# Decoder layer on one core: the attention's weights land and are split in another order

### Which function is being tuned?

```python
# x is (8, 256, 512) f32
x = x + attn(layernorm(x))
# attn, 16 heads of 32, h is the normalized x:
q = heads(h @ q_w.T + q_b)
k = heads(h @ k_w.T + k_b)
v = heads(h @ v_w.T + v_b)
qp, kp = elu(q) + 1.0, elu(k) + 1.0
kv = einsum('bhsd,bhse->bhde', kp, v)
z = einsum('bhsd,bhd->bhs', qp, kp.sum(axis=2))[..., None]
out = (einsum('bhsd,bhde->bhse', qp, kv) / (z + 1e-6)) @ o_w.T + o_b
x = x + xattn(ctx_2048, ctx_2048, layernorm(x), ssm_kernel, D, 8)
x = x + moe(layernorm(x))   # 16 experts, top 4, and a shared one
```

### What does the change do?

Q's weights are laid out in DRAM as four blocks of 128 output columns, loaded by four transfers, and split block by block: ScalarE makes a block's high half, VectorE its low half, and TensorE waits for a block's low half only before that block's matmuls of the first batch. The two tiles of the first batch are loaded by two transfers with a semaphore each. K's transfer is issued once the rows and the second block of Q have landed; V's and the second batch's rows follow, ahead of the bias rows, the masks, O's weights and O's bias. VectorE now makes K's and O's low halves too, instead of GpSimd. O's weights are split in the first batch's step: ScalarE's half behind the exponentials of K, VectorE's half between V's bias and the K-V mask.

```diff
@@ -207,19 +209,23 @@
             def load_w(i, w):
                 sp.dma_start(wstage[:, i], w.rearrange("(c p) n -> p c n", p=P)).then_inc(w_in[i], 16)
 
-            load_x(0, 1, 0)
+            sp.dma_start(X[:, 0], x[0, 0:P]).then_inc(x_first, 16)
+            sp.dma_start(X[:, 1], x[0, P:2 * P]).then_inc(x_in[0], 16)
             sp.dma_start(ident[:], c_ident).then_inc(x_in[0], 16)
-            load_w(0, qwT)
+            for c in range(DC):
+                sp.dma_start(wstage[:, 0, :, c * P:(c + 1) * P], qwT[c]).then_inc(wq_in[c], 16)
+            sp.wait_ge(x_in[0], 32)
+            sp.wait_ge(wq_in[1], 16)
             load_w(1, kwT)
-            sp.dma_start(qb[:], q_b).then_inc(consts_in, 16)
+            sp.dma_start(qb[:], q_b).then_inc(qb_in, 16)
+            load_w(2, vwT)
+            load_x(1, 2, 1)
             sp.dma_start(kb[:], bcast_rows(k_b)).then_inc(consts_in, 16)
             sp.dma_start(vb[:], bcast_rows(v_b)).then_inc(consts_in, 16)
-            sp.dma_start(ob[:], bcast_rows(o_b)).then_inc(consts_in, 16)
             sp.dma_start(block[:], c_block).then_inc(consts_in, 16)
             sp.dma_start(headm[:], c_head).then_inc(consts_in, 16)
-            load_w(2, vwT)
-            load_x(1, 2, 1)
             load_w(3, owT)
+            sp.dma_start(ob[:], bcast_rows(o_b)).then_inc(ob_in, 16)
 
 
             load_x(2, B, 2)
@@ -264,11 +270,7 @@
             nc.gpsimd.memset(v1[:, :, :, P:P + 1], 1.0).then_inc(memsets, 1)
             pool.wait_ge(memsets, 3)
             rstd(pool, 0, 0)
-            pool.wait_ge(w_hi, 2)
-            nc.gpsimd.tensor_tensor(WL[:, 1], wstage[:, 1], WH[:, 1].bitcast(F32), ALU.subtract).then_inc(ko_lo, 1)
             rstd(pool, 0, 1)
-            pool.wait_ge(w_hi, 4)
-            nc.gpsimd.tensor_tensor(WL[:, 3], wstage[:, 3], WH[:, 3].bitcast(F32), ALU.subtract).then_inc(ko_lo, 1)
             pool.wait_ge(ssm_in, 32)
             nc.gpsimd.tensor_tensor(kpad[:, P - 1:P], kpad[:, P - 1:P], dsk[:], ALU.add).then_inc(kpad_done, 1)
             wait_apart(pool, kpad_out, 16)
@@ -326,14 +328,19 @@
                 if not (isinstance(b, int) and b < 2):
                     qy_evac(b - 2)
                 k_evac(b)
-                if not first:
+                if first:
+                    split_hi(3)
+                else:
                     a_hi(b - 1)
                 if not last:
                     x_hi(b + 1)
 
-            split_hi(0)
+            for c in range(DC):
+                cols = slice(c * P, (c + 1) * P)
+                act.wait_ge(wq_in[c], 16)
+                act.activation(WH[:, 0, :, cols], wstage[:, 0, :, cols], ACT.Copy).then_inc(wq_hi, 1)
             x_hi(0)
-            for i in range(1, 4):
+            for i in range(1, 3):
                 split_hi(i)
             act.wait_ge(nqb_done, 1)
             step(0, first=True)
@@ -352,7 +359,10 @@
                 for t in range(TPB):
                     if ln == 0:
                         i = b if isinstance(b, int) and b < 2 else 2
-                        wait_apart(dve, x_in[i], 32 if i == 0 else 16)
+                        if i == 0 and t == 0:
+                            wait_apart(dve, x_first, 16)
+                        else:
+                            wait_apart(dve, x_in[i], 32 if i == 0 else 16)
                     else:
                         wait_apart(dve, x1_done, TPB * b + t + 1)
                     dve.bn_stats(stt[ln][:, t], X[:, TPB * b + t]).then_inc(bn[ln], 1)
@@ -445,12 +455,17 @@
                 qp(b)
                 if not last:
                     ln_norm(0, b + 1)
+                if first:
+                    dve.wait_ge(consts_in, 16 * 4)
                 k_bias(b)
                 if not first:
                     a_lo(b - 1)
                 k_phi(b)
                 v_bias(b)
-                if not first:
+                if first:
+                    w_lo_part(3)
+                    dve.wait_ge(ob_in, 16)
+                else:
                     x_add(b - 1)
                 kv_mask(b)
                 if not last:
@@ -461,15 +476,23 @@
                         att_norm(b)
                     ln_norm(1, b - 1)
 
+            def wq_lo_part(c):
+                cols = slice(c * P, (c + 1) * P)
+                dve.wait_ge(wq_hi, c + 1)
+                dve.tensor_tensor(WL[:, 0, :, cols], wstage[:, 0, :, cols], WH[:, 0, :, cols].bitcast(F32), ALU.subtract
+                                  ).then_inc(wq_lo, 1)
+
+            def w_lo_part(i):
+                dve.wait_ge(w_hi, i)
+                dve.tensor_tensor(WL[:, i], wstage[:, i], WH[:, i].bitcast(F32), ALU.subtract).then_inc(w_lo, 1)
+
             ln_stats(0, 0)
             ln_norm(0, 0)
-            def w_lo_part(i):
-                dve.wait_ge(w_hi, i + 1)
-                dve.tensor_tensor(WL[:, i], wstage[:, i], WH[:, i].bitcast(F32), ALU.subtract).then_inc(w_lo, 1)
-
-            w_lo_part(0)
+            for c in range(DC):
+                wq_lo_part(c)
             x_lo(0)
-            dve.wait_ge(consts_in, 16 * 6)
+            w_lo_part(1)
+            dve.wait_ge(qb_in, 16)
             dve.tensor_scalar(nqb[:], qb[:], -1.0, None, ALU.mult).then_inc(nqb_done, 1)
             w_lo_part(2)
             dve.wait_ge(memsets, 3)
@@ -512,8 +535,11 @@
             def qproj(b):
                 pe.wait_ge(xT_hi, TPB * (b + 1))
                 pe.wait_ge(xT_lo, TPB * (b + 1))
-                pe.wait_ge(kv_done, 4 * b)
+                if not (isinstance(b, int) and b == 0):
+                    pe.wait_ge(kv_done, 4 * b)
                 for c in range(DC):
+                    if isinstance(b, int) and b == 0:
+                        pe.wait_ge(wq_lo, c + 1)
                     o = PS[:, 4 + c // 2, (c % 2) * S:(c % 2 + 1) * S]
                     for hc in range(DC):
                         w = (0, hc, slice(c * P, (c + 1) * P))
@@ -572,7 +598,7 @@
                 qproj(b)
                 if not (isinstance(b, int) and b < 2):
                     t2(b - 2)
-                pe.wait_ge(ko_lo, 1)
+                pe.wait_ge(w_lo, 1)
                 pe.wait_ge(at_done, 2 * TPB * b)
                 token_proj(1, xTh, xTl, 0, k_ps)
                 if not first:
@@ -580,7 +606,7 @@
                 pe.wait_ge(w_lo, 2)
                 token_proj(2, xTh, xTl, 2, v_ps)
                 if not first:
-                    pe.wait_ge(ko_lo, 2)
+                    pe.wait_ge(w_lo, 3)
                     oproj(b - 1)
                 kv(b)
                 if not last:
@@ -589,8 +615,6 @@
 
             pe.wait_ge(x_in[0], 32)
             t1(0)
-            pe.wait_ge(w_hi, 1)
-            pe.wait_ge(w_lo, 1)
             step(0, first=True)
             step(1)
             with pe.Fori(2, B - 1) as b:
@@ -1752,7 +1776,7 @@
     p = np.arange(P)
     e = np.arange(NE)
     vals = [
-        f(x), f(c), f(np.asarray(L0_attn_q_w).T), f(np.asarray(L0_attn_k_w).T), f(np.asarray(L0_attn_v_w).T),
+        f(x), f(c), f(np.asarray(L0_attn_q_w).T.reshape(DC, P, DC, P).transpose(2, 1, 0, 3)), f(np.asarray(L0_attn_k_w).T), f(np.asarray(L0_attn_v_w).T),
         f(np.asarray(L0_attn_o_w).T), f(np.asarray(L0_attn_q_b).reshape(DC, P).T), f(L0_attn_k_b), f(L0_attn_v_b), f(L0_attn_o_b),
         f(L0_xattn_ssm_kernel), f(np.asarray(L0_xattn_D)[:, None]), f(np.asarray(L0_ffn_gate_weight).T),
         f(L0_ffn_expert_bias), f(gu), f(dn),
```

More of the change, by code:

```diff
@@ L126, in decoder_program @@
         x_in = [sem(f"x_in{i}") for i in range(3)]
-        w_in = [sem(f"w_in{i}") for i in range(4)]
+        x_first, qb_in, ob_in = sem("x_first"), sem("qb_in"), sem("ob_in")
+        w_in = [None] + [sem(f"w_in{i}") for i in range(1, 4)]
+        wq_in = [sem(f"wq_in{c}") for c in range(DC)]
+        wq_hi, wq_lo = sem("wq_hi"), sem("wq_lo")
         memsets = sem("memsets")
@@ L130, in decoder_program @@
         w_lo = sem("w_lo")
-        ko_lo = sem("ko_lo")
         bn = [sem(f"ln{i}_bn") for i in range(2)]
```

### Where does the old version spend its time?

The page is one execution under the profiler, slowest core; times in us unless marked ns, Lnnn a source line. Parts: engine busy times, 40 slices in busy tenths (PEclk is TensorE's granted clock), DMA queues, the critical chain, the costliest instruction groups (busy, mean ns, idle before and its releaser), DMA issues.

```text
span 938.9 us, 14009 instructions
## 1 busy us (share of the span) xinstructions
PE 864.2 (92%) x4371; PEld 711.4 (76%) x4371; DVE 589.3 (63%) x913; ACT 377.0 (40%) x605; POOL 389.5 (41%) x390
## 2 busy tenths in 40 slices
PE   4899999999899999889998857899999999999994
PEld 4788888888777777667886646677877787777874
DVE  5656666666469999999669945435443544354441
ACT  3323322233034333333542312555555555565552
POOL 2300000001136685451522132566566656665644
PEclk9999999999999999999999979999999999999998
DMA  9400000000027543330201145888888888898856
GB/s 314 145 1 1 1 0 0 0 0 12 10 65 208 156 112 101 112 91 26 95 23 20 54 144 188 225 201 186 203 195 199 185 198 202 201 182 203 199 114 90
DMA packets 49348, 109.46 MB, mean 117 GB/s; under 512 B 8801, under 2 KB 9313, under 8 KB 49185
## 3 DMA queue, kind: packets, MB, share of 16 engines
q0 software_dynamic: 17024, 40.48, 23.1%
q1 hardware_dynamic: 32288, 68.55, 22.7%
HBM read 78.35 MB, written 30.65 MB: 116 GB/s over the span
## 4 chain that ended last, share of the span: by engine, by line
PE 31%; DVE 9%; issue 6%; ACT 4%; DMA 2%; POOL 1%; POOLq 0%; ACTq 0%; DVEq 0%; SPq 0%
PE PS L187 9%; PE PS L185 9%; PE PS L186 9%; PE PS L1429 3%; DVE C_rounded L1651 2%; ACT wh L1242 2%; DVE QY_rounded L1676 1%; ACT hTh L1234 1%; DMA xg<-xs_d,idx 1%; DVE wl L1671 1%; DMA ws<-in_gu_w 1%; DVE Tz_rounded L1648 1%; POOL xg L1146 1%; PE PS L1357 1%; PE PS L1367 0%
## 5 line engine op out<-in xcount | busy, mean ns | idle before, releaser
L185 PE MATMUL PS<-QY_rounded,wh 128*128 128x512 f32 (+1 forms) x376 | 153.5, 408 | 1.2 <-ACT hh L1230 0.7
L187 PE MATMUL PS<-QY_rounded,wl 128*128 128x512 f32 (+1 forms) x376 | 146.4, 389 | 0.0
L1163 POOL DMA_INDIRECT out_y<-QY,idy x72 | 120.2, 1669 | 41.8 <-ACT QY L1253 29.1
L186 PE MATMUL PS<-QY_rounded,wh 128*128 128x512 f32 (+1 forms) x312 | 120.4, 386 | 0.0
L1146 POOL DMA_INDIRECT xg<-xs_d,idx x76 | 88.9, 1170 | 35.5 <-issue 18.1
L1686 DVE TENSOR_TENSOR hTl<-hh,hTh 128x512 fp32r<-128x512 f32 (+1 forms) x39 | 26.4, 678 | 114.8 <-ACT hTh L1234 114.8
L196 PE MATMUL PS<-qER,Tz 128*128 128x288 f32 x320 | 81.4, 409 | 9.0 <-DVE low_rounded L724 5.9
L249 POOL TENSOR_SCALAR var_eps<-mean_var 128x2 f32<-128x2 f32 x15 | 3.3, 219 | 197.2 <-DVE mean_var L360 197.2
L187 PEld LDWEIGHTS PS<-QY_rounded,wl 128*128 128x128 f32 x376 | 70.8, 188 | 15.1
L196 PE MATMUL PS<-prod,Tz 128*128 128x288 f32 x320 | 82.0, 413 | 0.1
L185 PEld LDWEIGHTS PS<-QY_rounded,wh 128*128 128x128 f32 x376 | 71.1, 189 | 13.2 <-ACT hh L1230 1.0
(11 more groups left out here) (208 smaller groups left out, 1871.4 us busy)
## 6 DMA issues: line engine op xcount, KB each, us to landing
ws<-in_gu_w SPq DMA_DIRECT2D x38, 512.0 KB, 5.2
ws<-in_dn_w SPq DMA_DIRECT2D x20, 512.0 KB, 5.3
C<-in_ctx SPq DMA_DIRECT2D x32, 256.0 KB, 2.6
Tz<-kpad_d SPq DMA_DIRECT2D x32, 256.0 KB, 3.3
xs_d<-xn SPq DMA_DIRECT2D x16, 256.0 KB, 2.0
out_y<-X SPq DMA_DIRECT2D x16, 256.0 KB, 4.6
X<-in_x SPq DMA_DIRECT2D x1, 3072.0 KB, 19.6
xg<-xs_d,idx POOLq DMA_INDIRECT x76, 4.6
```

Of the source, the lines that this page charges most:

```text
L185: pe.matmul(out_, lh, rh, start=first, stop=False)
L186: pe.matmul(out_, lh, rl, start=False, stop=False)
L187: return pe.matmul(out_, ll, rh, start=False, stop=last)
L1163: nc.gpsimd.indirect_dma_start(out=out, out_offset=bass.IndirectOffsetOnAxis(ap=idy[:, t:t + 1], axis=0), in_=yo[:, t], in_offset=None, co ...
```

### How fast was the old version?

| | |
|---|---|
| median of 3 executions | 937.71 us (935.67 to 941.3) |
| profiled execution | 940.8 us, span 938.9 us |
| mean granted TensorE clock | 0.982 |
| TensorE matmul busy | 864.2 us (92% of the span) |
| VectorE busy | 589.3 us (63%) |
| ScalarE busy | 377.0 us (40%) |
| GpSimd busy | 389.5 us (41%) |
| TensorE busy in 0 to 20 us | 6.52 us |
| in 20 to 35, 35 to 60, 60 to 100 us | 14.70, 22.34, 39.73 us |

### Faster or slower?

The edit hardly moved the run time (-0.45%).

| | before | changed |
|---|---|---|
| first comparison, median | 939.59 us (15 executions, 935.63 to 943.37) | 933.98 us (15, 932.39 to 938.84) |
| ratio, 95% interval | | 0.9955, 0.9937 to 0.9973 |
| second comparison, median | 939.81 us (20) | 933.35 us (9, 930.22 to 937.42) |
| ratio, 95% interval | | 0.9945, 0.9922 to 0.9968 |
| profiled execution | 940.8 us, span 938.9 | 933.86 us, span 931.8 |

A forecast was written before the change was run, and what follows sets the result against it. The prediction took TensorE as bound by a feeding chain in the first 40 us, then 92% busy to the end. Its terms, 3.4 + 1.9 + 1.5 - 0.5 = 6.3 us, took 937.7 to 931.4; predicted 931.5 us, range 928.5 to 936.0.

The forecast's parts named there:

- the start: First 40 us: splitting Q's weights in four blocks, VectorE working behind ScalarE, lets TensorE begin earlier; about 3.4 us saved.
- the gap ahead of the first K-V product: TensorE's wait there shrinks from 2.84 to about 0.9 us without GpSimd's split of O's weights; 1.9 us saved.
- the clock behind that gap: First K-V product, 3.62 us at granted clock 0.63 against 1.95 at full clock; a short gap returns 1.5 us.
- a cost: O's low half (2.29 us) on VectorE between V's bias and the K-V mask exposes about 0.5 us.
- a start gated by the rows' transfer: At the kernel's start, x's transfer holds up the beginning; named among likelier misses, ending near 934 us.
- a microsecond won here reaches the end nearly whole: After the first 40 us TensorE is 92% busy, so time won or lost there should reach the end nearly whole.

### Why the prediction came close, and which steps missed

The forecast was a gain of 6.3 us (to 931.5 us, range 928.5 to 936.0), as a sum of four independent terms (the start, the gap ahead of the first K-V product, the clock behind that gap, and a cost), with a chance of 0.67 on faster. Measured: 933.98 us, ratio 0.9955 (0.9937 to 0.9973), and in a second comparison 933.35 us, ratio 0.9945 (0.9922 to 0.9968). The direction and the range held; the gain, 4.9 us in the mean of all executions, is smaller than forecast. The sum started from a median of three executions, 937.71 us, while the median of the 15 in the comparison was 939.59, so the time that the sum gave was too low by that as well. That the total came close is luck in part: the terms don't add up one by one, the lead in the traces (7.0 us) is larger than the sum, and about 2 us of it don't show in the measured time. The miss that was named as likelier, a start gated by the rows' transfer and a time near 934 us, has the number but not the cause: the start came when it was forecast.

**The main cause.** The first batch's K-V product waited for two chains at once, and the change shortened both. One is TensorE's own: Q's weights land and are split, then Q's, K's and V's projections run; it reached the product at 34.7 us. The other went through O's weights, which the first batch doesn't use: ScalarE stood waiting for them to land before it evacuated Q's projection, GpSimd then split them, and VectorE was shut out until GpSimd had finished; that chain ended at 37.5 us. Three rows of the timeline of before show it:

```profile
22.81 1.92 ACT L290 ACTIVATE WH<-QY 128x2048 fp32r<-128x2048 f32 x1 [2.15 <-DMA QY<-in_owT]
...
24.63 0.45 ACT L302 ACTIVATE qER<-PS,nqb 128x256 f32<-128x256 f32 x1
...
26.09 4.62 POOL L271 TENSOR_TENSOR WL<-QY,WH 128x2048 fp32r<-128x2048 f32 x1
```

With the start alone changed, TensorE began 3.4 us earlier, idled 7.13 us ahead of the product, and the time was the same (939.63 us, ratio 1.0002, 0.9985 to 1.002). With O's split moved alone, the second batch came 1.4 us earlier (42.53 against 43.97 us) and the ratio was 0.9984 (0.9968 to 1.0001). In the changed kernel, which has both, the second batch came at 36.56 and 37.33 us in two traces, against 43.94 in the mean of four traces of before: 7.0 us earlier. By itself the start gives no lead and O's split 1.4 us (about 3 us without a wait of 1.62 us that another operation caused in that run); the rest of the 7.0 us exists only when both are made. The changed kernel also makes K's low half on VectorE and loads V's weights ahead of the biases (their split starts at 16.14 us instead of 18.74); no run took these two apart, and what they add isn't shown.

**Step: the start saves 3.4 us.** The size held: TensorE began at 12.03 us instead of 15.42. But it was counted as a gain by itself, and by itself it is worth nothing that could be measured. In four traces of the kernel before, the first projection started between 14.52 and 16.47 us and the K-V product between 37.12 and 37.54: the row that said so was ScalarE's wait for O's weights at 22.81 us, which the sum didn't use.

**Step: GpSimd's split of O delays VectorE, so the gap shrinks from 2.84 to about 0.9 us.** The gap is 0.83 us. The cause was named by half. To close the gap behind a start that is 3.9 us earlier (TensorE ends V's projection at about 30.8 us instead of 34.7), VectorE had to come 5.9 us earlier (34.7 + 2.84 against 30.8 + 0.83); GpSimd's operation accounts for 2.0 of them (3.19 less 1.22 us), and ScalarE's earlier evacuation of Q's projection, from 17.96 instead of 24.63 us on, gives the rest; with O's split moved alone it began at 21.10 us. The delay by GpSimd is an exclusion, as the run with O's low half back on GpSimd shows: VectorE's normalization took 5.30 us instead of 1.00 and ended 0.3 us after GpSimd's subtraction, and the gap was 3.44 us. The Trainium skill, "SBUF — State Buffer", section "Who interferes with whom", states that a VectorE instruction with two SBUF inputs and a GpSimd instruction that reads SBUF exclude each other for the whole of an instruction and don't share bandwidth; the `qpT` add of before (two SBUF inputs, ended 1.1 us after GpSimd's subtraction) agrees. The normalization reads a single SBUF tile beside its scalars and was shut out just the same.

**Step: the clock fell behind the gap, 1.5 us come back.** The size held. The product took 2.02 us instead of 3.62, at a granted clock of 1.00 instead of 0.63 (a mean over 4.5 us; at its lowest it was 0.50, the level of 1.2 GHz), and 1.59 us came back. With the gap filled by twelve matmuls whose results nothing uses, and nothing else made earlier, the product took 2.00 us: without the gap there is no fall. Not every gap costs the clock: one of 3.44 us left it at full speed, one of 1.97 us did not, and what decides it is open.

**Step: the split of O's weights, moved to VectorE, exposes 0.5 us.** It exposed 0.19 us ahead of the product of Q with the mask, since the K-V product and the transposes cover it. It is not safe in every order: with O's split moved alone, GpSimd's first operation for the convolution (1.90 us) had started 0.2 us before, VectorE's split took 3.8 us instead of 2.3, and TensorE waited for 1.62 us.

**Not in the sum.** Q's first projection took 7.50 us instead of 7.98 in the first trace of each kernel. It scatters between 7.57 and 8.31 us in four traces of the kernel before and took 7.95 us in a second trace of the changed one, so no gain can be read from it.

**Step: a microsecond won here reaches the end nearly whole.** This is the step that missed in the measured time. The lead at the second batch is 7.0 us, and it is whole at the end of the attention (the last masked product at 236.73 us against 243.94). The times differ by less: 58 executions of before average 939.3 us and 24 of the changed kernel 934.4, which is 4.9 us, plus or minus 1.0 (1.96 standard errors). In four traces of the kernel before, the time from the second batch to the end of the span was 891.7 to 899.5 us (mean 895.3), in two of the changed kernel 895.2 and 892.6; the 200 us of attention in it agree within 0.5 us, and all scatter comes behind, in the convolution and the experts. A delay of 3.7 us put ahead of the changed kernel made it 5.0 us slower, plus or minus 2.0, so a pure shift arrives whole or nearly so; yet that delayed kernel, with its second batch still 2.9 us ahead of before, took 0.9998 (0.9979 to 1.0016) of before's time. Against the mean of the 58 executions it gained 0.5 us, plus or minus 1.3, which is 2.4 us short of its lead; the changed kernel is 2.1 us short of its own. A fixed loss of about 2 us in the changed kernel would fit both better than a loss of a share of the lead, but no trace shows one. Where the 2 us go stays open: with a scatter of 2.1 us from one execution to the next (standard deviation), these traces can't place them.

### What carries over to other kernels?

When a change shortens one chain into a join, look for the other chains into it before adding the gain up: here 3.4 us at the start were worth nothing while ScalarE waited for weights that the first batch doesn't need. Put an engine's wait for late data behind all that others wait for from that engine. A long GpSimd operation between SBUF tiles beside VectorE's stream can cost VectorE nearly its whole length (4.3 of 4.9 us here). Put on VectorE, under TensorE's work, the same split took 2.3 us and made TensorE wait for 0.19 us.

### What did the runs show of the hardware?

- GpSimd's subtraction of 128x2048 (4.6 us) kept VectorE out until it was done: a scale of 128x4 took 2.46 to 4.00 us beside it in seven traces, ending at most 0.04 us after it each time, and 0.16 us alone; the 128x1024 add took 3.17 to 3.20 us and 1.22 us alone, the normalization of two tiles 5.30 us and 1.00 us alone. VectorE's two subtractions of an SBUF tile from a PSUM tile (1.28 us together, from 13.89 us in the kernel before) kept their length although GpSimd's had begun at 14.49. It works both ways: in the changed kernel GpSimd's 128x2 operation took 1.09 us instead of 0.23 beside VectorE's add.
- The granted clock fell behind gaps of TensorE of 1.97, 2.84, 2.99, 3.21 and 7.13 us and stayed full behind one of 3.44 us, one of 1.62 us and those of 0.83 us. After the gaps of 7.13 and 3.21 us the product took 3.78 us and the transposes behind it 1.63 and 1.91 us instead of 1.04. In the low stretches it was 0.50.
- With K's transfer and the biases issued right behind it, Q's transfer of 1 MB landed 7.9 us after its issue; in the changed kernel each of its four blocks landed in 5.0 us in the median, and K's, issued 5.6 us later (7.85 against 2.25 us), landed 5.2 us after its issue instead of 10.2 and was split from 13.03 us on instead of 12.50.
